# Who stores the summed rows and who fetches the last columns in layer 1 of a two-layer graph network

## The chip, the cores and the metric

The kernel runs on one core of a Trainium2 chip. A core has five engines with instruction streams of their own: TensorE (PE), VectorE (DVE), ScalarE (ACT), GpSimd (POOL) and SyncE (SP). SyncE computes nothing; it, ScalarE and GpSimd issue the transfers (DMAs), which run on 16 shared transfer engines. The metric is the device time of one execution in microseconds (us); less is better.

## The reference

Two layers over a graph of 12,500 nodes with 256 features and 200,000 edges, the edges sorted by their target `dst`. Layer 0 is an attention of four heads over 16 projected features each; layer 1 is a mean over the neighbours:

```python
msgs = x[src]                                                   # 200,000 rows of 256 floats
summed = jax.ops.segment_sum(msgs, dst, num_segments=num_nodes)
counts = jax.ops.segment_sum(jnp.ones(...), dst, num_segments=num_nodes)
out = relu((summed / maximum(counts, 1.0)) @ W_l.T + b_l + x @ W_r.T) + x
```

Each layer ends in a layer normalisation of its input plus its output. The change is in the `x[src]` and `segment_sum` of layer 1.

## The kernel before

The edges are laid over the 128 partitions, 1564 consecutive edges on each, and are worked through in 46 chunks of 34 columns (`C = 34`, `NCH = 46`). A column is one edge per partition, so 128 rows of the node table `x1` (1 KB each), which lie anywhere in DRAM.

Layer 1's edge stage has three slots in SBUF (`slot1[0..2]`, part of `sb_big`), so chunk c lies in slot c mod 3, and a round is three chunks (15 rounds and one chunk more). For one chunk:

1. GpSimd gathers the columns one by one (`gather_rows1`): an indirect transfer per column, 128 rows by the numbers in `idx`. It waits first until the slot's last content has been stored (`r_stored`).
2. VectorE (`sum_rows`, L1466) adds each column to a running sum per partition, which a keep mask restarts at each new target; the sums go to PSUM (`ps_V`). It begins when 24 columns have landed (`CA = 24`).
3. ScalarE copies the sums back into the slot, four columns at a time (`keep_sums`, L1053). In the first chunk of each round it also carries along one group of background work, which TensorE computes.
4. SyncE stores the slot to the DRAM tensor `rows1` (`store_rows1`): 24 columns (3072 KB, L509) as soon as they are copied, the other ten (1280 KB, L512) at the end.

One column is not gathered by GpSimd. The last column of slot 1 is fetched by SyncE row by row (`fetch_row1` and `fetch_rows`): it loads 16 byte offsets at a time from a staged line into registers (L432) and issues one copy of 1 KB per row (L435), 128 a round. The offsets were computed at the start (`row_bytes`) and are brought on one partition by a small transfer (L426). In a SyncE round (`rows1_round`) the order is: store chunk 0, background store and loads (L416, L380, L381), staging, store chunk 1, the 128 rows for the next round, store chunk 2.

Layer 0 fetches columns in the same way (SyncE the last of its second slot, ScalarE one more in every other round), 256 bytes a row, and there ScalarE already stores the results (L955). In these loops each row has two register moves ahead of its copy: one that takes the offset out of the loaded register (`snap`, L434), one that belongs to the copy itself (L435).

Of the kernel before, what the change touches and what calls it, by code (L numbers as in the profile page):

```python
# [15 lines left out]

# [32 lines left out]
def gnn_kernel(nc, x, src, dst, U, Dmat, head_w, W_l, b_l, W_r, out):  # L49
# [47 lines left out]
    with ExitStack() as ctx:  # L97
# [6 lines left out]
        def sem(name):  # L104
            return ctx.enter_context(nc.semaphore(name))
# [105 lines left out]
        row_bytes = [sb(f"row_bytes{k}", [P, n], I32) for k, n in ((0, NCH // 2), (1, NCH // S1))]  # L211
# [3 lines left out]
        row_bytes_act = sb("row_bytes_act", [P, NPAIR + 1], I32)  # L215
        stage_act = sb("stage_act", [1, P], I32)
# [54 lines left out]
        rows_counted = sem("rows_counted"); row_step = sem("row_step"); rows_known = sem("rows_known")  # L271
# [7 lines left out]
        kneg_done = sem("kneg_done"); kp_copied = sem("kp_copied"); mcar_done = sem("mcar_done"); max_done = sem("max_done")  # L279
# [22 lines left out]
        rows_scaled = sem("rows_scaled"); stage_loaded = sems("stage_loaded", 2); row_fetched = sems("row_fetched", 2)  # L302
# [13 lines left out]
        def zs_landed(s, pair, odd):  # L316
            return 16 * (C + (C - s) * odd) + 16 * (2 * (C - s) - s) * pair

# [31 lines left out]
        def _(sp):  # L350
# [71 lines left out]
            rows_at = [sp.alloc_register(f"row{k}") for k in range(RB)]  # L422

            def stage_rows(layer, i):
                with nc.allow_non_contiguous_dma(reason="a word of each partition"):
                    sp.dma_start(stage[0:1, layer, :], row_bytes[layer][:, bass.ds(i, 1)]  # L426
                                 ).then_inc(stage_loaded[layer], 16)

            def fetch_rows(layer, to, table, width):
                flat = table.rearrange("(a n) f -> a (n f)", a=1).bitcast(U8)  # L430
                for p0 in range(0, P, RB):
                    sp.load(rows_at, stage[0:1, layer, p0:p0 + RB])  # L432
                    for k in range(RB):
                        at_byte = sp.snap(rows_at[k], min_val=0, max_val=(N - 1) * 4 * width)  # L434
                        sp.dma_start(to[p0 + k:p0 + k + 1, :].bitcast(U8), flat[:, bass.ds(at_byte, 4 * width)]  # L435
                                     ).then_inc(row_fetched[layer], 16)
# [6 lines left out]
            def fetch_zx(i):  # L443
                stage_rows(0, i + 1)
                sp.wait_ge(stage_loaded[0], 16 * (i + 1))
                sp.sem_inc(gate, 1)
                wait(sp, zx_copied, i)
                sp.sem_inc(gate, 1)
                fetch_rows(0, zx[:, :], zu_rows, F)
# [3 lines left out]
            sp.wait_ge(rows_scaled, 3)  # L453
# [44 lines left out]
            def fetch_row1(i):  # L498
                sp.wait_ge(stage_loaded[1], 16 * (i + 1))
                sp.sem_inc(gate, 1)  # L500
                wait(sp, r_stored[1], 32 * i)
                sp.sem_inc(gate, 1)
                fetch_rows(1, slot1[1][:, C - 1, :], x1, D)

            def store_rows1(i, s):
                c = S1 * i + s

                sp.wait_ge(col_copied, c * NGC + CA // GC)
                sp.dma_start(edge_cols(rows1, c)[:, 0:CA, :], slot1[s][:, 0:CA, :]).then_inc(r_stored[s], 16)  # L509

                sp.wait_ge(col_copied, (c + 1) * NGC)
                sp.dma_start(edge_cols(rows1, c)[:, CA:C, :], slot1[s][:, CA:C, :]).then_inc(r_stored[s], 16)  # L512
# [12 lines left out]
            stage_rows(1, 0)  # L525
            fetch_row1(0)
# [3 lines left out]
            for k in range(S1 * NG, NCH - 2):  # L530
                store_rows1(k // S1, k % S1)
# [4 lines left out]
            for k in range(NCH - 2, NCH):  # L536
                store_rows1(k // S1, k % S1)
# [9 lines left out]
        def _(pool):  # L547
# [96 lines left out]
            def gather_rows1(i, s):  # L644
# [6 lines left out]
            rounds(pool, NCH // S1, lambda i: [gather_rows1(i, s) for s in range(S1)])  # L651
            for s in range(NCH % S1):
                gather_rows1(NCH // S1, s)
# [200 lines left out]
        def _(act):  # L854
# [59 lines left out]
            rows_at = [act.alloc_register(f"act_row{k}") for k in range(RB)]  # L914
# [6 lines left out]
            def fetch_rows(pair, first, n):  # L921
                if first == 0:
                    act.wait_ge(stage_act_loaded, 16 * (pair + 1))
                    act.sem_inc(gate, 1)
                    wait(act, zx_act_copied, pair)
                    act.sem_inc(gate, 1)
                for p0 in range(first, first + n, RB):
                    act.load(rows_at, stage_act[0:1, p0:p0 + RB])
                    for k in range(RB):
                        at_byte = act.snap(rows_at[k], min_val=0, max_val=(N - 1) * 4 * F)  # L930
                        act.dma_start(zx_act[p0 + k:p0 + k + 1, :].bitcast(U8), z_bytes[:, bass.ds(at_byte, 4 * F)]
                                      ).then_inc(act_fetched, 16)

            def weights_of_edges(i, pair, odd, with_background, last=False):
# [4 lines left out]
                for s in range(2):  # L939
# [21 lines left out]
                    if s == 1 and not last:  # L961
                        act.wait_ge(row_fetched[0], 16 * P * (i + 1))
# [5 lines left out]
            act.wait_ge(rows_scaled, 3)  # L968
# [73 lines left out]

            def keep_sums(i, s, with_background):
                c = S1 * i + s
                for g in range(NGC):
                    cols = slice(GC * g, min(GC * (g + 1), C))
                    if g < NGC - 1:
                        act.wait_ge(col_summed, c * C + GC * (g + 1) + 1)
                    else:
                        act.wait_ge(car1_saved, c + 2)  # L1050
                    width = (cols.stop - cols.start) * D
                    first_word = (g % 2) * GC * D if g < NGC - 1 else 2 * GC * D
                    act.copy(slot1[s][:, cols, :],  # L1053
                             V0[:, first_word:first_word + width].rearrange("p (c f) -> p c f", f=D)
                             ).then_inc(col_copied, 1)
                    if with_background and g <= GB:
                        background_step(1, i, g)

            rounds(act, NG, lambda i: [keep_sums(i, s, s == 0) for s in range(S1)])
# [6 lines left out]
        def _(dve):  # L1066
# [39 lines left out]
            dve.tensor_scalar(frow[:, :], Q[1][:, 0:NB], -1.0, 0.0, ALU.add, ALU.max).then_inc(row_step, 1)  # L1106
            dve.wait_ge(row_step, 1)
# [84 lines left out]
            for k, step, width in ((0, 2, F), (1, S1, D)):  # L1192
                last_cols = src_i[:, 0:NCH // step * step * C].rearrange("p (i c) -> p i c", c=step * C)[:, :, 2 * C - 1]
                dve.tensor_scalar(row_bytes[k][:, :], last_cols, float(4 * width), None, ALU.mult
                                  ).then_inc(rows_scaled, 1)
# [8 lines left out]
            def edge_chunks(i, pair, odd):  # L1204
                for s in range(2):
# [9 lines left out]
                    dve.tensor_scalar(kneg, kp, -1.0, -LOWEST, ALU.add, ALU.mult).then_inc(kneg_done, 1)  # L1215
                    dve.tensor_copy(mx[s][:, :, 0:1], mx[1 - s][:, :, C:C + 1]).then_inc(mcar_done, 1)
# [19 lines left out]
                    dve.wait_ge(kneg_done, c + 1)  # L1236
                    dve.wait_ge(mcar_done, c + 1)
# [208 lines left out]
            def sum_rows(i, s):  # L1446
# [4 lines left out]
                for j in range(C):  # L1451
                    if j == 0:
                        dve.wait_ge(r_gathered[0][s], 16 * CA * (i + 1))
                        dve.wait_ge(car1_saved, c + 1)
                    elif j == CA:
                        dve.wait_ge(r_gathered[1][s], 16 * (C - CA - (s == 1)) * (i + 1))
                    if j == C - 1 and s == 1:
                        dve.wait_ge(row_fetched[1], 16 * P * (i + 1))
# [74 lines left out]
```

## Time and profile before

| | us |
|---|---|
| time, three runs | 4517.79, 4522.81, 4532.48 (median 4522.81) |
| span of the profiled execution, its own time here | 4527.6 |
| GpSimd busy in the span | 3300.4 (73%) |
| VectorE busy | 2281.5 (50%) |
| ScalarE busy | 785.6 (17%) |
| TensorE busy | 931.8 (21%) |
| layer 1's edge stage, 2404 to 4349: busy GpSimd, VectorE, ScalarE | 1464.6, 797.7, 453.7 of 1945 |

Issuing a transfer from SyncE or ScalarE is not counted as busy, so SyncE has no row; its work is seen in the timeline, where its rows are marked SPq (ScalarE's transfers ACTq). "issue" is time in which an engine waited for nothing that the profile shows.

### The profile page before, as it was taken

Reading aid. Unit: us, or ns where it says so; the run is one execution under the profiler, and the core shown is the slowest. Engines: PE = TensorE matmul, PEld = TensorE weight load, DVE = VectorE, ACT = ScalarE, POOL = GpSimd, SP = SyncE. Lnnn points to the kernel's source line nnn. Section 1 sums busy time; section 2 is a strip of 40 time slices with the busy share of each in tenths; the row PEclk is TensorE's granted clock in tenths of the full one; section 3 lists DMA queues with packets and bytes.
Section 4 is the critical chain, followed back from the end, with each engine's and each line's share of the span. In section 5 each row is a group of like instructions: output and inputs, shape, how many; then the busy total and the mean of one; then the engine's idle time right before and its main releaser. Section 6 shows DMA issues by size and latency. Waiting matters only on the chain. (4 is left out here: it accounts for less than half of the span.)

```text
span 4527.6 us, 46280 instructions
## 1 busy us (share of the span) xinstructions
PE 931.8 (21%) x3091; PEld 613.9 (14%) x3091; DVE 2281.5 (50%) x9502; ACT 785.6 (17%) x1441; POOL 3300.4 (73%) x3493
## 2 busy tenths in 40 slices
PE   7301112111112000000293221122222221112027
PEld 7301101001001000000151110011111111001025
DVE  2107656666566666566473444344344344334348
ACT  2001101001001000000052222222222222222125
POOL 6677777777777777777565777777777777777755
PEclk6555555556556555555585555555555555555569
DMA  9803243333333322224284656666666666666769
GB/s 349 316 27 123 87 132 97 97 122 97 98 122 96 109 81 89 81 81 138 70 269 161 223 206 213 241 240 241 240 228 214 229 213 207 219 240 232 256 219 322
DMA packets 347584, 795.44 MB, mean 176 GB/s; under 512 B 94902, under 2 KB 235419, under 8 KB 317796
## 3 DMA queue, kind: packets, MB, share of 16 engines
q1 hardware_dynamic: 164706, 380.87, 23.6%
q0 software_dynamic: 137712, 276.64, 20.2%
q10 hardware_dynamic: 44818, 135.00, 7.7%
q14 instruction: 338, 2.77, 0.2%
q8 instruction: 10, 0.16, 0.0%
HBM read 420.40 MB, written 371.83 MB: 175 GB/s over the span
## 5 line engine op out<-in xcount | busy, mean ns | idle before, releaser
L575 POOL DMA_INDIRECT sb_big<-x,sb_idx x1549 | 1464.6, 946 | 502.8 <-issue 471.8
L575 POOL DMA_INDIRECT sb_big<-zu_rows,sb_idx x1531 | 1445.2, 944 | 478.4 <-issue 466.3
L1466 DVE SCALAR_TENSOR_TENSOR ps_V<-ps_V,sb_keepc,sb_big 128x256 f32<-128x256 f32 x1518 | 747.6, 493 | 132.7 <-ACT sb_big L1053 79.4
L1053 ACT COPY sb_big<-ps_V 128x1024 f32<-128x1024 f32 (+1 forms) x414 | 399.5, 966 | 1288.2 <-DVE ps_V L1466 1285.3
L762 PE MATMUL ps_T<-sb_ident,sb_xg 128*128 128x128 f32 x392 | 114.6, 390 | 2402.6 <-ACT sb_tileT L898 1225.0
L1466 DVE SCALAR_TENSOR_TENSOR ps_V<-ps_E,sb_keepc,sb_big 128x256 f32<-128x256 f32 x46 | 22.7, 492 | 1020.4 <-DMA sb_big<-x,sb_idx 981.0
L762 PEld LDWEIGHTS ps_T<-sb_ident,sb_xg 128*128 128x128 f32 x392 | 72.1, 201 | 2461.0 <-ACT sb_tileT L898 1236.2
L1272 DVE TENSOR_TENSOR_SCAN sb_big<-ps_E,sb_big 128x34 f32<-128x34 f32 x2944 | 355.3, 203 | 1.6
L1220 DVE TENSOR_TENSOR_SCAN ps_V<-ps_V,sb_big 128x34 f32<-128x34 f32 x2944 | 354.6, 206 | 0.0
L1229 DVE TENSOR_TENSOR sb_big<-ps_V,sb_big 128x2176 f32<-128x2176 f32 x46 | 111.4, 2421 | 351.3 <-DMA sb_big<-zu_rows,sb_idx 351.3
L575 POOL DMA_INDIRECT sb_hn<-rows,sb_nidx x196 | 189.5, 967 | 75.3 <-issue 53.6
L773 PE MATMUL ps_O<-sb_WT,sb_tileT 128*128 128x256 f32 x392 | 203.4, 674 | 0.0
L943 ACT ACTIVATE sb_ex_sb<-ps_E 128x136 f32<-128x136 f32 x46 | 13.0, 283 | 848.6 <-DVE ps_E L1250 848.6
L785 PE MATMUL ps_T<-sb_ident,sb_scratch 128*64 128x128 f32 x4 | 1.1, 421 | 771.5 <-DVE sb_scratch L1303 771.5
L1212 DVE COPY ps_V<-sb_keep 128x34 f32 (+1 forms) x46 | 9.4, 204 | 291.8 <-DMA sb_big<-z_at_start 276.1
L773 PE MATMUL ps_O<-sb_M,sb_tileT 128*128 128x256 f32 x392 | 133.7, 472 | 28.9 <-ACT sb_hn L904 26.3
L575 POOL DMA_INDIRECT sb_hn<-in_dst_dram,sb_frow_i x98 | 95.9, 978 | 49.6 <-issue 29.6
L1255 DVE TENSOR_TENSOR sb_big<-sb_big,ps_E 128x2176 f32<-128x2176 f32 x46 | 111.4, 2422 | 35.1 <-ACT ps_E L946 35.1
L773 PEld LDWEIGHTS ps_O<-sb_WT,sb_tileT 128*128 128x128 f32 x392 | 115.2, 324 | 81.3 <-ACT sb_tileT L898 45.5
L770 PE MATMUL ps_O<-sb_bias,sb_ones_row 1*128 1x256 f32 x196 | 119.4, 710 | 9.0 <-ACT sb_hn L904 6.5
L601 POOL DMA_INDIRECT z_at_start<-sb_big,sb_scat_i x98 | 95.0, 969 | 31.9 <-issue 31.9
L1231 DVE TENSOR_REDUCE sb_logit<-sb_big 128x136 f32<-128x2176 f32 x46 | 111.4, 2421 | 1.6
(240 smaller groups left out, 1845.7 us busy)
## 6 DMA issues: line engine op xcount, KB each, us to landing
rows<-sb_big SPq DMA_DIRECT2D x46, 3072.0 KB, 10.7
rows<-sb_big SPq DMA_DIRECT2D x46, 1280.0 KB, 13.8
rows<-sb_big ACTq DMA_DIRECT2D x46, 1224.0 KB
z_at_start<-sb_big ACTq DMA_DIRECT2D x46, 1088.0 KB, 8.7
sb_big<-z_at_start SPq DMA_DIRECT2D x46, 1088.0 KB, 5.2
sb_zx<-zu_rows SPq DMA_DIRECT2D x2816, 0.2 KB
sb_big<-x SPq DMA_DIRECT2D x1920, 1.0 KB
sb_xg<-in_x_dram SPq DMA_DIRECT2D x36, 768.0 KB, 6.2
```

What stands on the lines that cost most here:

```text
L575: pool.indirect_dma_start(to, None, table, bass.IndirectOffsetOnAxis(ap=index.bitcast(U32), axis=0), **more).then_inc(done, 16)
L601: pool.indirect_dma_start(z_at_start, bass.IndirectOffsetOnAxis(ap=scat_i[:, b:b + 1].bitcast(U32), axis=0), zu[:, b, :], None).then_inc(z ...
L762: mm = pe.transpose(T[0][:, k * P:(k + 1) * P], xg[0][:, b, k * P:(k + 1) * P], ident[:, :])
L770: pe.matmul(o, ones_row[:, :], bias[:, :], start=True, stop=False)
L773: mm = pe.matmul(o, tileT[m % 2][:, k * P:(k + 1) * P], right_of[:, k, :], start=(layer == 0 and k == 0), stop=(k == KD - 1))
L1053: act.copy(slot1[s][:, cols, :], V0[:, first_word:first_word + width].rearrange("p (c f) -> p c f", f=D)).then_inc(col_copied, 1)
L1220: ins = dve.tensor_tensor_scan(zd_full[:, :, f], kp_ps, zd[s][:, :, f], 0.0, ALU.mult, ALU.add)
L1229: dve.tensor_tensor(zd[s], zd_full, zs[s], ALU.mult).then_inc(product_done, 1)
L1231: dve.tensor_reduce(logit[:, :, :].rearrange("p h c -> p c h"), zd[s].rearrange("p c (h r) -> p c h r", r=R), AX_X, ALU.add).then_inc(zd_u ...
L1255: dve.tensor_tensor(zs4, zs4, wide, ALU.mult).then_inc(weighted, 1)
L1272: ins = dve.tensor_tensor_scan(row0[s][:, :, f], ex[:, 0, f // R, :], zs[s][:, :, f], 0.0, ALU.mult, ALU.add)
L1466: dve.scalar_tensor_tensor(out=sums_at(j), in0=before, scalar=keepc[:, j:j + 1], in1=slot1[s][:, j, :], op0=ALU.mult, op1=ALU.add).then_in ...
```

## The change

In layer 1, ScalarE now issues the two stores of each chunk, directly behind its copies, and fetches the last column of slot 2 row by row: 64 rows after chunk 0 of a round and 64 after chunk 1. SyncE no longer stores there. It fetches the last column of slot 0 (but for the first chunk and the last) and of slot 1, so 256 rows a round, and stages two lines of offsets. GpSimd gathers 33 columns of each chunk but of the first and the last. In all row fetches of both layers the offset is used in the register it was loaded to (`donate=True`), without the move ahead. Three semaphores are merged into others. The core of the diff:

```diff
+            def load_batch(words):
+                at = next(batch)
+                regs = [sp.alloc_register(f"row{at}_{k}") for k in range(RB)]
+                sp.load(regs, words)
+                return regs
...
-                    sp.load(rows_at, stage[0:1, layer, p0:p0 + RB])
+                    rows_at = load_batch(words[:, p0:p0 + RB])
                     for k in range(RB):
-                        at_byte = sp.snap(rows_at[k], min_val=0, max_val=(N - 1) * 4 * width)
+                        at_byte = sp.snap(rows_at[k], donate=True, min_val=0, max_val=(N - 1) * 4 * width)
...
             def rows1_round(i, last_background=False):
-                store_rows1(i, 0)
                 bg_store(1, i)
                 if not last_background:
                     bg_load(1, i + 1)
-                stage_rows(1, i + 1)
-                store_rows1(i, 1)
-                fetch_row1(i + 1)
-                store_rows1(i, 2)
+                for s in range(2):
+                    stage_row1(i + 1, s)
+                for s in range(2):
+                    fetch_row1(i + 1, s)
...
-                for j in range(C - 1 if s == 1 else C):
+                for j in range(C if alone else C - 1):
                     gather(slot1[s][:, j, :], x1, idx[s][:, j:j + 1], r_gathered[int(j >= CA)][s])
...
+            def fetch_row1(i, first, n):
+                if first == 0:
+                    act.wait_ge(stage_act_loaded, STAGED_ACT + 16 * (i + 1))
+                    act.sem_inc(gate, 1)
+                    wait(act, r_stored[2], 32 * i)
+                    act.sem_inc(gate, 1)
+                for p0 in range(first, first + n, RB):
+                    at = next(batch)
+                    rows_at = [act.alloc_register(f"act_row{at}_{k}") for k in range(RB)]
+                    act.load(rows_at, stage_act[0:1, p0:p0 + RB])
+                    for k in range(RB):
+                        at_byte = act.snap(rows_at[k], donate=True, min_val=0, max_val=(N - 1) * 4 * D)
+                        act.dma_start(slot1[2][p0 + k:p0 + k + 1, C - 1, :].bitcast(U8),
+                                      x1_bytes[:, bass.ds(at_byte, 4 * D)]).then_inc(row1_fetched[2], 16)
...
+                    if g == CA // GC:
+                        act.wait_ge(col_copied, c * NGC + CA // GC)
+                        act.dma_start(edge_cols(rows1, c)[:, 0:CA, :], slot1[s][:, 0:CA, :]).then_inc(r_stored[s], 16)
...
+                act.wait_ge(col_copied, (c + 1) * NGC)
+                act.dma_start(edge_cols(rows1, c)[:, CA:C, :], slot1[s][:, CA:C, :]).then_inc(r_stored[s], 16)
+                if not (isinstance(i, int) and i == NCH // S1):
+                    if s < 2:
+                        fetch_row1(i, 64 * s, 64)
+                    if s == 1:
+                        stage_row1(i + 1)
```

On SyncE, the loop over layer 1's rounds began before with the stores of chunk 0 and the background (`rows` is `rows1`, `own` and `sb_xg` belong to the background, an ISA row is a wait or a register operation; the names in brackets are the semaphores waited for):

```order
L509 ISA [waits col_copied]
L509 DMA rows<-sb_big 128x6144
L511 ISA
L512 ISA [waits col_copied]
L512 DMA rows<-sb_big 128x2560
L415 REGISTER_ALU
L416 ISA [waits bg_done1]
L416 DMA own<-sb_hn 128x7x256
L380 ISA [waits bg_done1]
L380 DMA sb_xg<-x 128x6x256
L381 ISA
L381 DMA sb_xg<-x 128x256
```

Now the loop of SyncE begins with the background, and behind two stagings the first of the two fetches of 128 rows stands at once:

```order
L424 ISA [waits bg_done1]
L424 DMA own<-sb_hn 128x7x256
L388 ISA [waits bg_done1]
L388 DMA sb_xg<-x 128x6x256
L389 ISA
L389 DMA sb_xg<-x 128x256
L511 ISA
L511 DMA sb_stage<-sb_row_bytes_0 1x128x1
L511 REGISTER_ALU
L511 DMA sb_stage<-sb_row_bytes_1 1x128x1
L515 ISA
L40 REGISTER_ALU [waits stage_loaded]
```

The stores, L509 and L512, are gone from SyncE, and of its round only the background, the stagings and 16 blocks of 16 row copies are left.

On ScalarE, the second chunk of the first round reads now (`sb_stage_act` holds the offsets for slot 2; three more pairs of load and copies like the last follow):

```order
L1082 COPY sb_big<-ps_V 128x1024 [waits col_summed] x7
L1088 DMA rows<-sb_big 128x6144 [waits col_copied]
L1082 COPY sb_big<-ps_V 128x1024 [waits col_summed]
L1082 COPY sb_big<-ps_V 128x512 [waits car1_saved]
L1093 DMA rows<-sb_big 128x2560 [waits col_copied]
L1066 TENSOR_LOAD sb_stage_act
L1069 DMA sb_big<-x 1x1024 x16
```

Before, those nine copies stood in a row with nothing between or behind them; now the stores and four blocks of row copies stand ahead of the next chunk's copies.

## Rows read from the trace of the kernel before

**Rows 1.** The page's costliest groups: GpSimd's gathers of layer 1 and layer 0.

```profile
L575 POOL DMA_INDIRECT sb_big<-x,sb_idx x1549 | 1464.6, 946 | 502.8 <-issue 471.8
L575 POOL DMA_INDIRECT sb_big<-zu_rows,sb_idx x1531 | 1445.2, 944 | 478.4 <-issue 466.3
```

**Rows 2.** Timeline (start us, length us, work) at the stage's start and end.

```profile
2403.62 0.37 SPq L380 DMA_DIRECT2D sb_xg<-x  x1
...
2404.36 0.94 POOL L575 DMA_INDIRECT sb_big<-x,sb_idx  x1 [31.07 <-DMA x<-sb_big]
...
4330.60 17.96 DVE L1466 SCALAR_TENSOR_TENSOR ps_V<-ps_V,sb_keepc,sb_big 128x256 f32<-128x256 f32 x33
```

**Rows 3.** Timeline of SyncE over one round of layer 1.

```profile
3022.39 61.17 SPq L435 DMA_DIRECT2D sb_big<-x  x128
...
3084.54 0.38 SPq L512 DMA_DIRECT2D rows<-sb_big  x1
3092.28 0.35 SPq L509 DMA_DIRECT2D rows<-sb_big  x1
...
3099.33 1.09 SPq L416 DMA_DIRECT2D own<-sb_hn  x1
3100.64 5.49 SPq L380 DMA_DIRECT2D sb_xg<-x  x1
...
3116.61 0.71 SPq L426 DMA_DIRECT2D sb_stage<-sb_row_bytes  x1
```

**Rows 4.** SyncE's row fetches: instructions by line (ns min/median/max), and eleven rows in a row.

```profile
L434 SPq MOVE  x4736: 34/34/48, 350.3 to 4218.6; - x198
L435 SPq MOVE sb_big<-x x1920: 29/29/38, 2411.2 to 4218.6; - x192
L435 SPq DMA_DIRECT2D sb_big<-x x1920: 237/241/349, 2411.3 to 4218.7; - x192
L432 SPq TENSOR_LOAD <-sb_stage x120: 1150/1230/1275, 2410.0 to 4211.3; - x120
3024.12 4.24 SPq L435 DMA_DIRECT2D sb_big<-x  x11
```

**Rows 5.** SyncE's waits in layer 1's edge stage: total us, times, longest.

```profile
SPq L509 <- ACT sb_big L1053: 308.7, 19, 42.7
SPq L512 <- ACT sb_big L1053: 152.3, 30, 10.5
SPq L502 <- DMA rows<-sb_big: 139.7, 14, 10.3
```

**Rows 6.** Timeline of SyncE in layer 0, from one fetch to the next.

```profile
800.21 25.24 SPq L435 DMA_DIRECT2D sb_zx<-zu_rows  x50
828.71 2.47 SPq L441 DMA_DIRECT2D sb_big<-z_at_start  x2
831.43 0.42 SPq L416 DMA_DIRECT2D own<-sb_hn  x1
...
837.57 0.57 SPq L426 DMA_DIRECT2D sb_stage<-sb_row_bytes  x1
845.69 63.00 SPq L435 DMA_DIRECT2D sb_zx<-zu_rows  x128
```

**Rows 7.** Timeline of layer 1's first chunk: SyncE's first fetch, ScalarE's last copy.

```profile
2411.29 61.05 SPq L435 DMA_DIRECT2D sb_big<-x  x128
...
2466.36 0.59 ACT L1053 COPY sb_big<-ps_V 128x512 f32<-128x512 f32 x1
```

**Rows 8.** Transfers issued in the stage: KB each, median us to landing.

```profile
rows<-sb_big SPq DMA_DIRECT2D x46, 1280.0 KB, 13.8
...
sb_stage<-sb_row_bytes SPq DMA_DIRECT2D x14, 0.5 KB, 8.2
```

**Rows 9.** Layer 0: a ScalarE store, SyncE's copies at 862.0 to 865.6, the store's queue.

```profile
861.23 0.41 ACTq L955 DMA_DIRECT2D rows<-sb_big  x1
L435 SPq DMA_DIRECT2D sb_zx<-zu_rows x4: 231/711/924, 862.0 to 864.6; - x4
q10 hardware_dynamic: 143, 1.25, 93.1%
```

**Rows 10.** Layer 0: ScalarE's row copies, from 828.5 to 834.4 and over 32 rows.

```profile
L931 ACTq DMA_DIRECT2D sb_zx_act<-zu_rows x15: 234/235/242, 828.4 to 834.1; - x15
827.81 15.70 ACTq L931 DMA_DIRECT2D sb_zx_act<-zu_rows  x32
```

**Rows 11.** Queue of a 3072 KB store, 3006.5 to 3014.5: packets, MB, share of 16 engines.

```profile
q1 hardware_dynamic: 128, 3.15, 102.6%
```

More of the change, by code:

```diff
@@ L15 @@
 from contextlib import ExitStack
+from itertools import count
 import concourse.bass as bass
@@ L215, in gnn_kernel @@
         row_bytes_act = sb("row_bytes_act", [P, NPAIR + 1], I32)
+        row_bytes1 = [sb(f"row_bytes1_{k}", [P, NCH // S1 + 1], I32) for k in range(S1)]
         stage_act = sb("stage_act", [1, P], I32)
@@ L317, in zs_landed, with alone @@
             return 16 * (C + (C - s) * odd) + 16 * (2 * (C - s) - s) * pair
+        def alone(i, s):
+            return s == 0 and isinstance(i, int) and i == 0
         def edge_cols(dram, c):
@@ L420, in _, with fetch_rows @@
             sp.wait_ge(zcar_loaded, 16)
[L422 to L429, printed above, removed]
+            batch = count()
+            def load_batch(words):
[3 more added lines that the diff above has]
+                return regs
+            def fetch_rows(words, to, table, width, done):
                 flat = table.rearrange("(a n) f -> a (n f)", a=1).bitcast(U8)
                 for p0 in range(0, P, RB):
-                    sp.load(rows_at, stage[0:1, layer, p0:p0 + RB])
+                    rows_at = load_batch(words[:, p0:p0 + RB])
                     for k in range(RB):
-                        at_byte = sp.snap(rows_at[k], min_val=0, max_val=(N - 1) * 4 * width)
+                        at_byte = sp.snap(rows_at[k], donate=True, min_val=0, max_val=(N - 1) * 4 * width)
                         sp.dma_start(to[p0 + k:p0 + k + 1, :].bitcast(U8), flat[:, bass.ds(at_byte, 4 * width)]
-                                     ).then_inc(row_fetched[layer], 16)
+                                     ).then_inc(done, 16)
             def load_zd(i):
@@ L443, in fetch_zx @@
             def fetch_zx(i):
-                stage_rows(0, i + 1)
-                sp.wait_ge(stage_loaded[0], 16 * (i + 1))
+                with nc.allow_non_contiguous_dma(reason="a word of each partition"):
+                    sp.dma_start(stage[0:1, 0, :], row_bytes[:, bass.ds(i + 1, 1)]).then_inc(stage_loaded, 16)
+                sp.wait_ge(stage_loaded, 16 * (i + 1))
                 sp.sem_inc(gate, 1)
@@ L495, in _, with stage_row1, fetch_row1 @@
                 sp.wait_ge(n_stored[0][s], 32 * (NG // 2))
-            def fetch_row1(i):
-                sp.wait_ge(stage_loaded[1], 16 * (i + 1))
+            def stage_row1(i, s):
+                with nc.allow_non_contiguous_dma(reason="a word of each partition"):
+                    sp.dma_start(stage[0:1, s, :], row_bytes1[s][:, bass.ds(i, 1)]).then_inc(stage_loaded, 16)
+            def fetch_row1(i, s):
+                sp.wait_ge(stage_loaded, STAGED + 16 * (2 * i + 1))
                 sp.sem_inc(gate, 1)
-                wait(sp, r_stored[1], 32 * i)
+                wait(sp, r_stored[s], 32 * i)
                 sp.sem_inc(gate, 1)
[L503 to L512, printed above, removed]
+                fetch_rows(stage[0:1, s, :], slot1[s][:, C - 1, :], x1, D, row1_fetched[s])
             def rows1_round(i, last_background=False):
-                store_rows1(i, 0)
                 bg_store(1, i)
@@ L647, in gather_rows1 @@
                 pool.sem_inc(gate, 1)
[L648 removed]
+                for j in range(C if alone else C - 1):
                     gather(slot1[s][:, j, :], x1, idx[s][:, j:j + 1], r_gathered[int(j >= CA)][s])
[L651 removed]
+            rounds(pool, NCH // S1, lambda i: [gather_rows1(i, s, alone(i, s)) for s in range(S1)])
             for s in range(NCH % S1):
[L653 removed]
+                gather_rows1(NCH // S1, s, True)
             for s in range(S1):
@@ L912, in background @@
                     background_step(layer, g, b)
-            rows_at = [act.alloc_register(f"act_row{k}") for k in range(RB)]
+            batch = count()
             z_bytes = zu_rows.rearrange("(a n) f -> a (n f)", a=1).bitcast(U8)
@@ L1041, in _, with stage_row1 @@
             node_groups(0)
+            for s in range(2):
+                act.wait_ge(n_stored[0][s], 32 * (NG // 2))
+            x1_bytes = x1.rearrange("(a n) f -> a (n f)", a=1).bitcast(U8)
+            def stage_row1(i):
+                with nc.allow_non_contiguous_dma(reason="a word of each partition"):
+                    act.dma_start(stage_act[0:1, :], row_bytes1[2][:, bass.ds(i, 1)]).then_inc(stage_act_loaded, 16)
+            def fetch_row1(i, first, n):
[5 more added lines that the diff above has]
+                for p0 in range(first, first + n, RB):
+                    at = next(batch)
+                    rows_at = [act.alloc_register(f"act_row{at}_{k}") for k in range(RB)]
+                    act.load(rows_at, stage_act[0:1, p0:p0 + RB])
[3 more added lines that the diff above has]
+                                      x1_bytes[:, bass.ds(at_byte, 4 * D)]).then_inc(row1_fetched[2], 16)
             def keep_sums(i, s, with_background):
```

59 lines of the change are left out of this document (31 added, 28 removed).

## The prediction

> **What bounds the kernel now.** I read the table of the program's lines first, for the stretch in which the change sits. In layer 1's edge stage GpSimd issues 1549 gathers of one column each; a gather is busy 946 ns and 471.8 us of its idle time are "issue" (0.305 us a gather), so one goes out every 1.251 us, and only the 31.1 us ahead of the first are a wait for data [rows 1]. The timeline puts the first gather at 2404.36 and the end of the last column's sum at 4348.56 [rows 2]: 1944.2 us, of which 1549 x 1.251 = 1937 are GpSimd's beat. A round of three chunks has 34 + 33 + 34 = 101 gathers, 126.3 us. In this stretch VectorE and ScalarE wait for it.
>
> The second view is SyncE's timeline of one round [rows 3]. Its 128 row copies take 61.17 us behind a load of words of 1.23 us [rows 4], and the view of its waits says how much of the stage it stands idle: 308.7 + 152.3 + 139.7 us are the three that count, 600.7 us over 14 rounds, 42.9 a round [rows 5]. So SyncE now works 83.4 us of 126.3. This is the number on which the change turns: SyncE is given a second fetch that is longer than its idle time.
>
> **The change, part by part.**
>
> *GpSimd.* 14 columns of slot 0 and 15 of slot 2 leave it: 29 x 1.251 = 36.3 us. A round would be 99 x 1.251 = 123.8 us. If nothing else became the bound, this is the whole gain.
>
> *SyncE, a row.* Per row it now issues a move, a second move and the copy: 34 + 29 + 241 ns, and eleven rows take 4.24 us [rows 4], so (4.24 - 0.24) / 10 = 0.400 us a row: 96 ns are gaps between the three. The change drops the first move. It is worth at least its own 34 ns and at most 66 with a third of the gaps: 4.4 to 8.4 us a fetch. I take 55 ns, 7.0 us, nearer the upper end because a gap goes with each instruction. A fetch becomes 1.23 + 61.17 - 7.0 = 55.4 us (54.0 to 58.0), two are 110.8 (108 to 116).
>
> *SyncE, between the fetches.* The loop's way back, one store and two loads of the background, now two loads of row numbers, and the wait until these have landed, which before was hidden behind two stores' waits and now stands in front of the first fetch. Layer 0 has the same sequence: from the last copy at 825.45 (800.21 + 25.24) to the first at 845.69 are 20.24 us [rows 6]. Off go the two z loads (828.71 to 831.43, 2.7) and the load of words already counted (1.3); on goes the second load of row numbers (0.57 and a gap, 0.65): 16.9. Lower end: the stage's start, where background load and row numbers alone take from 2403.62 to 2411.29 less 1.3, 6.4 [rows 2, 7], and with a way back of 3.3 [rows 6], a store and the second row numbers 11. Upper end: this stage's own rows, 7.4 for the way back (3084.92 to 3092.28), 18.0 for the background (3099.33 to 3117.32), 0.65, and 8.2 for the landing [rows 3, 8]: 34. Those lie behind 4352 KB of stores in the same queue, which leave it, so I take layer 0's 17.
>
> *SyncE beside ScalarE's stores.* The stores now come from another queue and fall into SyncE's fetches. This stage shows no row copy beside a store: all 1920 take 237 to 349 ns [rows 4]. Layer 0 does: ScalarE's store of 1224 KB is issued at 861.23, and from 862.0 to 865.6 SyncE issues 4 copies, median 711 ns, longest 924, where 0.39 us a row would give 9, while that store's queue has 93.1% of the transfer engines [rows 9]. A whole fetch there takes 63.00 us [rows 6] though its copies' floor is 13 ns lower (224 against 237); 61.17 - 1.7 = 59.5, so two stores cost 3.5 us, 1.75 each. Lower bound none: ScalarE's own copies beside SyncE's two z loads stay at 234 to 242 ns [rows 10]. Upper bound: SyncE stands still for all of a store; a 3072 KB store holds the engines at 102.6% for 8 us [rows 11], a third of that for 1280 KB. A round has six stores, one of the small ones falls between the fetches: by count 5 x 1.75 = 8.8 us, by bytes (3 x 3072 + 2 x 1280) / 1224 x 1.75 = 16.8, at a standstill 3 x 8 + 2 x 3.3 = 31. I take 15, near the bytes, because in [rows 9] the loss lasts as long as the store's data moves.
>
> The Trainium skill, DMA: Bandwidth & Descriptors, section Queues, rings and completion order, says that a transfer engine goes round the queues packet by packet. By that, one row would pass behind each of the 8 packets that an engine has of a store: as estimates 0.6 us lost for 1224 KB, where the trace shows 1.75 [rows 6, 9], and 5 us for 3072 KB; 17 us a round, and 4732 us for the kernel.
>
> *The round of SyncE*: 110.8 + 17 + 15 = 142.8 us against GpSimd's 123.8. So SyncE becomes the bound, and lateness adds up round by round.
>
> *The stage's length then.* Chunk 0's last copy ends at 2466.95 and its store lands some 13.8 us later [rows 7, 8], so the first fetch for slot 0 starts at 2481, 77 us into the stage. From there 14 rounds, less the last gap: 14 R - 17. Behind the last fetch: the row's landing, chunk 43's end and ScalarE's second half of slot 2's column, which chunk 44's copies stand behind, and two sums. ScalarE's 32 rows take 15.70 [rows 10] and a load of 1.2, less 1.8 for the moves, so 64 rows 30; 26 columns that can't run ahead 14 (26 x 0.54, from 17.96 for 33 in [rows 2]), chunk 45 18.5, the rest 4: 66. Length = 77 + 14 R - 17 + 66, against 1944.2: **difference = 14 R - 1818 us**. At R = 142.8 it is +181. It is nil at 129.9, and below 127.3 the full -36.3 comes, because then the slack between fetch and use covers the excess.
>
> *ScalarE.* It gains six stores (0.4 each) and two half fetches (30) a round. Its chain is 3 x 18.5 + 60 + 2.4 + 3 for the loop, less the 8 columns that VectorE runs ahead twice (8.6): 112 us, below 123.8. So I cost it at nothing while SyncE or GpSimd is slower. VectorE at 0.54 us a column has half of each round free.
>
> *Layer 0* loses the same moves on two engines, and VectorE one wait a chunk; it is on GpSimd's beat too (1531 gathers, 466.3 of 478.4 us idle are issue [rows 1]), so nothing. Two more small operations at the start lie in VectorE's waits: nothing.
>
> **Rivals.**
> 1. *GpSimd stays the bound.* Without loss beside the stores R = 127.8, and the gain is nearly whole: 4522.8 - 36 = 4487. For it: [rows 10], flat copies beside large loads, and that the shares between the fetches may be nearer 11. Against it: [rows 9], the very case of ScalarE's store beside SyncE's copies. It decides from R = 129.9 down.
> 2. *The loss goes by the number of stores.* R = 110.8 + 17 + 8.8 = 136.6, +94: 4617.
> 3. *SyncE nearly stands still during stores.* 24 KB per partition instead of 9.6 make each packet longer; 25 us a round, R = 152.8, +321: 4844.
> 4. *ScalarE becomes the bound*, because its copies queue behind its own 1280 KB store as SyncE's background did (3100.64 for 5.49 us [rows 3]). 112 + 2 x 5.5 = 123: about GpSimd's beat, so within 5 us of rival 1.
>
> **How the numbers follow.** Runs of this kernel differ by 0.33% (4517.79 to 4532.48), so 0.3%, 13.6 us, is about what a measurement tells from no change. Forecast with R between 139 and 149: 0.40. Rival 2 with R from 131 to 139: 0.22. Rival 3 above 149: 0.14. R within 1 us of 129.9: 0.07, no change. Rivals 1 and 4: 0.17, faster. So slower 0.76, same 0.07, faster 0.17. The predicted time is 4522.8 + 181 = 4704 us (the profiled execution spans 4527.6, 4.8 above the median, so 4709 by its own time). The likeliest case alone is 4650 to 4790. The range goes from 4505, which leaves out most of rival 1, to 4870, which takes in rival 3's price; the sum of all upper ends (R = 181) is left out, as the three would have to meet.
>
> **What the next profile would show.** Right: SyncE's idle time in the stage nearly gone, GpSimd's wait for stores of x1's rows grown to some 200 us, VectorE waiting for row copies rather than gathers; copies of 0.7 us and more in clusters behind each ScalarE store; a fetch of 60 us or more. Wrong: copies flat at 241 ns and a fetch near 55 us would be rival 1; a row still at 0.400 us would mean that the dropped move cost nothing. The prediction falls if the row's own 0.345 us or the 17 us between fetches are off by more than a tenth together with no loss at the stores.

## The result, and the profile after

| | before | after |
|---|---|---|
| time, median of 4 runs each, us | 4520.3 | 4785.7 (4771.7 to 4797.8) |
| ratio | | **1.058** (95%: 1.056 to 1.060) |
| span of the profiled execution | 4527.6 | 4769.9 |
| layer 1's edge stage, first gather to end of the last chunk's sum | 1944.2 | 2198.6 |

The change makes the kernel 5.8% slower, 265 us by the medians; 4704 us had been forecast, in a range of 4505 to 4870. The profiled executions differ by 242.3 us, and the stage holds all of it: +254.4. Ahead of the stage 13.3 us are missing, and behind it stand 180.2 us against 179.0. The start of the stage is not shown to be an effect of the change: in the runs below, all with the same layer 0, it lies anywhere between 2391 and 2419 us. The other 23 us between the profiles and the medians come from the choice of execution: the profiled one of before lies 7 above its median and that of after 16 below.

The page's costliest groups after (columns as in [rows 1]):

```profile
L577 POOL DMA_INDIRECT sb_big<-x,sb_idx x1520 | 1436.9, 945 | 727.7 <-issue 540.5
L577 POOL DMA_INDIRECT sb_big<-zu_rows,sb_idx x1531 | 1444.8, 944 | 480.4 <-issue 466.6
L1512 DVE SCALAR_TENSOR_TENSOR ps_V<-ps_V,sb_keepc,sb_big 128x256 f32<-128x256 f32 x1518 | 747.5, 492 | 1314.1 <-ACT sb_big L1082 1092.4
L1082 ACT COPY sb_big<-ps_V 128x1024 f32<-128x1024 f32 (+1 forms) x414 | 399.6, 966 | 1537.7 <-issue 1083.9
```

GpSimd issues 29 gathers less at the same 945 ns each, and yet its stage is longer: its idle time grew by 225 us beside [rows 1]. So it no longer sets the pace. VectorE stands 1092 us waiting for ScalarE's copies, and ScalarE's copies stand behind 1084 us of "issue", in which ScalarE issues its row fetches and stores and takes the loop's way back. That looks as if ScalarE were the bound; the next views tell more.

SyncE's timeline of one round (start, length, work), which answers to [rows 3], and the engine's waits in the whole stage, which answer to [rows 5]:

```profile
3065.96 0.44 SPq L424 DMA_DIRECT2D own<-sb_hn  x1
3066.62 0.49 SPq L388 DMA_DIRECT2D sb_xg<-x  x1
3067.31 2.95 SPq L389 DMA_DIRECT2D sb_xg<-x  x1
3070.41 2.03 SPq L511 DMA_DIRECT2D sb_stage<-sb_row_bytes  x2
3079.74 129.12 SPq L445 DMA_DIRECT2D sb_big<-x  x256
3211.76 0.44 SPq L424 DMA_DIRECT2D own<-sb_hn  x1
```

```profile
SPq L516 <- DMA sb_stage<-sb_row_bytes: 102.8, 14, 9.8
SPq L488 <- DMA rows<-sb_big: 42.7, 1, 42.7
SPq L537 <- DMA rows<-sb_big: 9.1, 1, 9.1
```

From background store to background store are 145.8 us. Of its 600.7 us of idle time SyncE has kept 102.8, all of it the landing of the row numbers (the two other rows are single waits ahead of and behind the rounds); it never waits for a store. Over all rounds (14 first fetches of a loop, from 2475.5 to 4391.3) the period is 147.4 us.

What became of a row copy, away from a store and beside one. This view gives the duration of the instructions of one line (ns min/median/max, first and last start) in a window of 7 us; the first is 3131 to 3138, the second 3143 to 3150, behind a ScalarE store:

```profile
L445 SPq DMA_DIRECT2D sb_big<-x x18: 237/237/272, 3130.9 to 3137.8; - x18
L445 SPq DMA_DIRECT2D sb_big<-x x7: 779/1048/1377, 3142.8 to 3149.5; - x7
```

The store's row in the timeline, and the queues in the second window (packets, MB, share of 16 engines; q10 is ScalarE's, q1 SyncE's):

```profile
3141.89 0.35 ACTq L1088 DMA_DIRECT2D rows<-sb_big  x1
```

```profile
q10 hardware_dynamic: 102, 2.51, 93.1%
q1 hardware_dynamic: 5, 0.00, 0.1%
```

While the store's 3072 KB move, seven row copies go out in place of 18. Their own packets are not slow (five take 0.1% of 16 x 7 us, under 0.2 us together); the instruction that issues them is. On this the Trainium skill, Perfetto Trace Analysis, section DMA Instruction — HWDGE (DVE, Sync), says that the span reported of such an instruction is the wait for the shared descriptor generator, its use and the push of the semaphore, and not the movement of the data; the trace agrees, with 1048 ns of issue beside packets of under 50 ns. What holds the issue up no run here shows. That it goes with the stores holds for the whole loop: of its 3584 row copies 345 take over 400 ns, and within 200 ns of 342 of these, packets of ScalarE's stores move; of the other 3239 that is so for 183.

### The profile page after: what moved, and what is told of

Its sections match the earlier page's. It is cut to its first block and busy times, and to the rows that moved or that the text cites. A ratio compares the mean times of both kernels' runs of the same rounds, so it can differ in the third digit from the quotient of the medians.

```text
span 4769.9 us, 47905 instructions
## 1 busy us (share of the span) xinstructions
PE 916.5 (19%) x3091; PEld 607.8 (13%) x3091; DVE 2282.4 (48%) x9507; ACT 784.8 (16%) x1441; POOL 3273.7 (69%) x3464
## 5 line engine op out<-in xcount | busy, mean ns | idle before, releaser
L577 POOL DMA_INDIRECT sb_big<-x,sb_idx x1520 | 1436.9, 945 | 727.7 <-issue 540.5
L775 PE MATMUL ps_O<-sb_M,sb_tileT 128*128 128x256 f32 x392 | 134.0, 473 | 28.8 <-ACT sb_hn L906 26.0
L1006 ACT ACTIVATE sb_big<-sb_hn,sb_shiftm,sb_rstd 128x256 f32<-128x256 f32 x196 | 104.7, 594 | 34.7 <-DVE sb_shiftm L1427 34.7
## 6 DMA issues: line engine op xcount, KB each, us to landing
rows<-sb_big ACTq DMA_DIRECT2D x46, 3072.0 KB, 11.1
```

What stands on the lines that cost most here:

```text
L577: pool.indirect_dma_start(to, None, table, bass.IndirectOffsetOnAxis(ap=index.bitcast(U32), axis=0), **more).then_inc(done, 16)
L775: mm = pe.matmul(o, tileT[m % 2][:, k * P:(k + 1) * P], right_of[:, k, :], start=(layer == 0 and k == 0), stop=(k == KD - 1))
L1006: done = act.activation(normed[s][:, b, :], hg[s][:, b, :], ACT.Identity, bias=shiftm[s][:, b:b + 1], scale=rstd[s][:, b:b + 1])
```

## The experiments

All are edits of the changed kernel; the diffs show the core of each, without the semaphore counts that follow from it. Each ratio is to runs of the kernel before on the same chip. That kernel's medians on the three chips used are 4519.2, 4521.9 and 4531.1 us, so times of different experiments compare to some 10 us only. Rounds and fetches are means over the loop, from the first row copy of one round to that of the next and to the round's last.

**1. Stores cut small.** Each chunk's two stores become nine.

```diff
+def store_cols(s, c, first, end):
+    for a in range(first, end, 4):
+        b = min(a + 4, end)
+        act.dma_start(edge_cols(rows1, c)[:, a:b, :], slot1[s][:, a:b, :]).then_inc(r_stored[s], 16)
...
-act.dma_start(edge_cols(rows1, c)[:, 0:CA, :], slot1[s][:, 0:CA, :]).then_inc(r_stored[s], 16)
+store_cols(s, c, 0, CA)
...
```

The first 24 columns go in six stores, the last ten are cut alike, into 4, 4 and 2.

> The changed kernel with each chunk's two stores cut into nine of at most four columns, so that a packet holds 4 KB of a partition and not 24 or 10; same bytes, same queue, same place. In the changed kernel a SyncE round is 147.4 us: 104 us of undisturbed row copies, some 27 of copies that are issued late, of which about 21 fall within 10 us behind a ScalarE store, and 17 between the fetches. Theory (SyncE is the bound, and beside a store its row copies go out one for each packet of the store, 0.92 us for 24 KB): a 4 KB packet takes 0.16 us, less than a row's 0.33, so the loss goes down to under 10 us, the round to 126 to 132 us and the time to 4485 to 4570. Rival (the loss goes with the bytes that the store moves, however they are cut): as the changed kernel, 4770 to 4800. Rival (ScalarE's chain is the bound): 21 more issues of 0.4 us a round, 8 us, so 4880 to 4910.

Measured: 4832.1 us, 1.067 (1.065 to 1.070). No theory's number. Row copies beside the cut stores are as late as before, and ScalarE's chain has become longer by its stores, which now wait too: six in 5.51 us. The view of SyncE's line beside them, 3417 to 3424, and from the timeline six of ScalarE's stores:

```profile
L446 SPq DMA_DIRECT2D sb_big<-x x8: 273/994/1127, 3417.1 to 3423.9; - x8
```

```profile
3411.67 5.51 ACTq L1076 DMA_DIRECT2D rows<-sb_big  x6
```

In the later rounds SyncE's fetches shorten (to some 121 us) while the round stays at some 148: there SyncE waits for ScalarE's part of the background (54 us in seven rounds), so ScalarE's chain sets the round. So this run had two things in it, and experiments 7 and 8 separate them.

**2. Slot 0's column back to GpSimd.** SyncE fetches slot 1's column alone.

```diff
 def alone(i, s):
-    return s == 0 and isinstance(i, int) and i == 0
+    return s == 0
...
-for s in range(2):
-    stage_row1(i + 1, s)
-for s in range(2):
-    fetch_row1(i + 1, s)
+stage_row1(i + 1, 1)
+fetch_row1(i + 1, 1)
```

> The changed kernel with slot 0's last column given back to GpSimd; SyncE fetches slot 1's only, ScalarE stores and fetches slot 2's as in the change. Theory (SyncE's two fetches are the bound): SyncE then needs some 52 + 17 + 15 = 84 us a round, GpSimd with 100 gathers 125.1, so GpSimd is the bound again and the time is 15 to 35 us below the kernel before, 4485 to 4510. Rival (ScalarE's chain of copies, stores and half fetches is the bound): stays within 40 us of the changed kernel, 4740 to 4790.

Measured: 4678.9 us, 1.035 (1.032 to 1.037). SyncE now waits 624.2 us for stores, so it is out of the way, and the kernel is still 157 us slower than before. My theory of one bound falls. ScalarE's timeline of one round shows the other:

```profile
3423.48 0.34 ACTq L1091 DMA_DIRECT2D rows<-sb_big  x1
3427.75 29.31 ACTq L1067 DMA_DIRECT2D sb_big<-x  x64
3457.17 1.01 ACT L1080 COPY sb_big<-ps_V 128x1024 f32<-128x1024 f32 x1 [34.16 <-issue]
...
3473.24 0.39 ACTq L1091 DMA_DIRECT2D rows<-sb_big  x1
3477.80 30.29 ACTq L1067 DMA_DIRECT2D sb_big<-x  x64
...
3508.83 1.01 ACT L1080 COPY sb_big<-ps_V 128x1024 f32<-128x1024 f32 x1 [35.74 <-issue]
...
3524.90 0.39 ACTq L1091 DMA_DIRECT2D rows<-sb_big  x1
3532.56 1.01 ACT L1080 COPY sb_big<-ps_V 128x1024 f32<-128x1024 f32 x1 [7.81 <-issue]
```

The round runs from the copy at 3394.52 to that at 3532.56, 138.0 us: 29.0 for the chunk with the background work, 33.7 to the next copy (4.3 from the store to the first row, where the load of words stands behind the store, 29.3 for 64 rows), 16.1 for the chunk, 35.6, 16.1 and 7.7 for the loop's way back. Each copy within a chunk waits only 1.1 us for VectorE's sums. ScalarE's chain, with VectorE's sums in it, is a bound of its own, 9 us below SyncE's.

**3. Slot 2's column back to GpSimd.** ScalarE stores but fetches nothing.

```diff
-for j in range(C if alone else C - 1):
+for j in range(C if alone or s == 2 else C - 1):
...
-    if s < 2:
-        fetch_row1(i, 64 * s, 64)
-    if s == 1:
-        stage_row1(i + 1)
```

> The changed kernel with slot 2's last column given back to GpSimd: ScalarE stores but fetches no rows, SyncE fetches both columns. Theory (SyncE is the bound, and its row copies are late only beside the stores' data): the round stays at 143 to 149 us and the time at 4730 to 4800, the tail being some 30 us shorter without ScalarE's last half fetch. Rival (ScalarE's chain is the bound): 60 us a round leave it, so GpSimd becomes the bound, 4490 to 4520. Rival (two engines that fetch rows disturb each other): the part of the loss that falls beside ScalarE's rows, 3 us a round, some 40 us in all beside the tail.

Measured: 4770.5 us, 1.055 (1.051 to 1.058), as the theory of SyncE has it. The round is 148.7 us without any row copy of ScalarE's, so two engines that fetch rows at once do not disturb each other by anything that counts (late copies are 25.7 a round here and 24.6 with ScalarE's fetches). VectorE's waits in the stage are now for SyncE's rows:

```profile
DVE ps_V L1506 <- DMA sb_big<-x: 1053.7, 25, 44.5
DVE ps_V L1506 <- DMA sb_big<-x,sb_idx: 161.1, 8, 23.7
DVE ps_V L1506 <- ACT sb_big L1082: 83.0, 67, 1.7
```

Beside the page of after, where 1092 us were waits for ScalarE, this shows how little such a row tells of the bound when two chains are nearly alike. With both chains in place VectorE waited only 170.9 us for SyncE's rows, 12 a round, near the 9 by which SyncE's chain is the longer one; the rest of the round stood with ScalarE.

**4. Row numbers a round early.** Each line of offsets is staged behind the fetch that used the last.

```diff
-for s in range(2):
-    stage_row1(i + 1, s)
 for s in range(2):
     fetch_row1(i + 1, s)
+    if not last_background:
+        stage_row1(i + 2, s)
```

> The changed kernel with each line of row numbers brought one round earlier, right behind the fetch that used the last, so that SyncE no longer waits for its landing (102.8 us of waiting in 14 rounds of the changed kernel). Theory (SyncE is the bound): the round falls by some 7 us and the time by 90 to 110 us, to 4675 to 4700. Rival (what bounds the round is on ScalarE or at the stores): SyncE waits somewhere else instead and the time stays within 20 us of the changed kernel.

Measured: 4725.2 us, 1.043 (1.040 to 1.047): 60 us off the changed kernel, between the theory's 90 to 110 and the rival's 20. The wait for the landing fell from 102.8 to 8.3 us, but the round only from 147.4 to 143.2.

**5. The move kept** ahead of SyncE's row copies in layer 1.

```diff
-at_byte = sp.snap(rows_at[k], donate=True, min_val=0, max_val=(N - 1) * 4 * width)
+at_byte = sp.snap(rows_at[k], donate=width == F, min_val=0, max_val=(N - 1) * 4 * width)
```

> The changed kernel with the register move kept ahead of each of SyncE's row copies in layer 1 (0.397 us a row as before, and not 0.330). Theory (SyncE's rows are on the path that sets the round): 256 rows x 0.067 us = 17 us a round, 14 rounds, 240 us more, so 5000 to 5050, less what the moves hide beside the stores (a quarter of the rows are late there), so not below 4960. Rival (ScalarE's chain sets the round): under 60 us more.

Measured: 4995.7 us, 1.102 (1.097 to 1.106) from two runs, some 200 more than the changed kernel; the round grows by 14.5 to 161.9 us. SyncE's rows are on the path, move by move, less the part that falls beside a store.

**6. The stores alone.** Experiments 2 and 3 together; SyncE fetches slot 1's column, ScalarE stores.

```diff
-for j in range(C if alone else C - 1):
+for j in range(C if alone or s == 2 else C - 1):
...
-if j == C - 1 and s == 0 and not (isinstance(i, int) and i in (0, NCH // S1)):
-    dve.wait_ge(row1_fetched[0], 16 * P * i)
-elif j == C - 1 and s > 0:
+if j == C - 1 and s == 1:
```

> The changed kernel with the columns of slots 0 and 2 both given back to GpSimd: ScalarE issues the stores, SyncE fetches slot 1's column alone, without the dropped move. The theory now: the change makes two chains of a round longer than GpSimd's beat, SyncE's of 147 us and, beside it, ScalarE's of 138 (seen when slot 0's column was given back: 29 for the chunk with the background, 16.5 for each other, 33 and 35 for the half fetches with what stands in front of them, 7 for the way back). With both fetches gone ScalarE needs some 70 us and SyncE 85, so GpSimd's 126.3 bounds again and the time is that of the kernel before within 12 us, 4508 to 4532. Rival (the stores' new place costs by itself): above 4540, with VectorE or GpSimd waiting for stores.

Measured: 4530.8 us beside 4531.1, 0.9995 (0.998 to 1.001). No change, as expected. So the stores' new place, the dropped moves of both layers and the merged semaphores come to nothing together, and the loss needs at least one of the two added fetches. The page has GpSimd's beat again, nearly that of [rows 1]:

```profile
L575 POOL DMA_INDIRECT sb_big<-x,sb_idx x1549 | 1464.7, 946 | 500.1 <-issue 471.7
```

SyncE's single fetch is 61.6 us there, though its rows alone are worth 51: 10 us are lost beside the stores, the dropped move has paid for them, and neither shows in the time.

**7. Slot 2 back and the numbers early.** The edits of experiments 3 and 4 together: SyncE's chain by itself.

```diff
-    if s < 2:
-        fetch_row1(i, 64 * s, 64)
...
+    if not last_background:
+        stage_row1(i + 2, s)
```

> Slot 2's column given back to GpSimd and the row numbers brought a round early: SyncE's chain alone. In the changed kernel with the numbers early the round was 143.3 us and not 140, while SyncE waited for nothing at the numbers. Theory (ScalarE's chain of 138 to 143 took over there): with ScalarE's fetches gone the round is SyncE's own, 103 us of rows, 28 beside the stores and some 10 between, 141, and the time 4655 to 4700. Rival (the gap between the fetches does not shrink, because the way back and the background's transfers are late themselves): round 145 and more, 4730 to 4770.

Measured: 4691.3 us, 1.035 (1.032 to 1.037). The round is 143.3 us: 132.2 from the first row to the last and 11.1 to the next. Beside experiment 3 (131.2 and 17.5) the gap has lost 6.4 us, of which 5.7 were the wait for the landing there, and 1.0 was given back in the fetches. It is also the round of experiment 4, so the theory that ScalarE's chain had taken over there falls. What experiment 4 is slower by, 34 us by the medians, lies for the most part behind the last row copy, where its profile has 68.3 us and this one 39.4, without ScalarE's last half fetch.

**8. The same with the stores cut small.** The edits of experiments 1 and 7 together: the cut where ScalarE has room.

```diff
+for a in range(first, end, 4):
...
-        fetch_row1(i, 64 * s, 64)
...
+        stage_row1(i + 2, s)
```

> Slot 2's column given back to GpSimd, the row numbers a round early, and each chunk's stores cut into nine of at most four columns (4 KB packets): the cut stores where SyncE's chain alone sets the round (143.2 us with whole stores, 131.5 of them the two fetches, 103 of these undisturbed). In the first run with cut stores a row copy beside a store still took some 1 us to issue, and so did ScalarE's own stores. Theory (a row copy beside a store waits in its issue, as long as that store's data moves, however it is cut): the fetches stay at 128 to 136 us and the time within 30 us of the kernel with whole stores, 4660 to 4720. Rival (one row copy for each packet of the store): the loss goes below 10 us, GpSimd's 125.1 bounds, 4500 to 4550. Rival (the loss goes by the number of stores): nine in place of two a chunk, so well above 4800.

Measured: 4686.8 us, 1.036 (1.035 to 1.038); fetches of 131.8 us beside 132.2. The line of SyncE beside a cut store, 3513 to 3520, and the queues in the same window:

```profile
L446 SPq DMA_DIRECT2D sb_big<-x x8: 240/1192/1301, 3513.0 to 3519.5; - x8
```

```profile
q10 hardware_dynamic: 604, 2.21, 85.1%
q1 hardware_dynamic: 14, 0.01, 0.4%
```

604 packets of the store in place of 102 move in the 7 us, each a sixth as large, and the row copies are as late as beside whole ones. Late copies (over 400 ns) are 28.6 a round with a median of 1038 ns, beside 27.9 of 1043 ns with whole stores. The pace of a row beside a store hangs neither on the packets' size nor on the number of stores.

**9. The same as 7 with one store a chunk**, of all 34 columns at the chunk's end.

```diff
-act.dma_start(edge_cols(rows1, c)[:, 0:CA, :], slot1[s][:, 0:CA, :]).then_inc(r_stored[s], 16)
...
-act.dma_start(edge_cols(rows1, c)[:, CA:C, :], slot1[s][:, CA:C, :]).then_inc(r_stored[s], 16)
...
+def store_cols(s, c, first, end):
+    if end == C:
+        act.dma_start(edge_cols(rows1, c), slot1[s][:, :, :]).then_inc(r_stored[s], 16)
```

> Slot 2's column given back to GpSimd, the row numbers a round early, and each chunk stored by one store of all 34 columns at its end (4352 KB) in place of two: the same bytes in half as many stores. Theory (the loss goes with the time for which the stores' data moves): fetches of 127 to 134 us, and the time within 40 us of the kernel with two stores, 4650 to 4730, since the slots come free no earlier. Rival (the loss goes by the number of stores): half of some 28 us a round less, GpSimd's beat nearly reached, 4500 to 4560.

Measured: 4708.1 us, 1.042 (1.040 to 1.044). Half as many stores do not halve the loss: 23.0 us a round beside 28.7, and part of the difference is that one store in three now moves between the fetches, which last 126.5 us with 17.9 between them. With 8, the number of stores is out; of the causes tried, the time for which their data moves is what remains.

**10. The rows split.** Slot 0's column to GpSimd as in 2; of slot 2's, ScalarE fetches 64 rows behind chunk 0 and SyncE 64 behind slot 1's.

```diff
-    if s < 2:
-        fetch_row1(i, 64 * s, 64)
+    if s == 0:
+        fetch_row1(i, 0, 64)
...
-    fetch_rows(stage[0:1, s, :], slot1[s][:, C - 1, :], x1, D, row1_fetched[s])
+    fetch_rows(stage[0:1, s - 1, :], slot1[s][:, C - 1, :], x1, D, row1_fetched[s], 64 * (s - 1))
...
-for s in range(2):
+for s in (1, 2):
     fetch_row1(i + 1, s)
```

The last argument is the first row fetched.

> The changed kernel with slot 0's column given back to GpSimd, and slot 2's column split: ScalarE fetches its first 64 rows behind chunk 0, SyncE the other 64 behind slot 1's column. GpSimd has 34 + 33 + 33 = 100 gathers a round, 125.1 us; ScalarE's chain is 138 less a half fetch of 35, so 103; SyncE's is 52.4 + 26.2 for rows, 17 between and some 16 beside the stores, so 112. Theory of the two chains: both lie under GpSimd's beat, and the time is 10 to 22 us below the kernel before, 4498 to 4512. Rival (SyncE's second half must wait for chunk 2's store and comes too late, or the stores cost more in shorter rounds): no faster than before, 4520 or more.

Measured: 4515.6 us beside 4531.1, 0.997 (0.995 to 0.999): 0.3% faster than the kernel before, which the interval bears out though it is too small to count as a change by a margin of 2%, and much faster than the changed kernel. SyncE's round has room again (192 rows in 96.6 us, then 28.5 until the next, 13 of them a wait for stores), and the period is GpSimd's 125.1 us, with no wait of GpSimd's for stores left in the rounds:

```profile
L579 POOL DMA_INDIRECT sb_big<-x,sb_idx x1534 | 1450.3, 945 | 495.5 <-issue 467.3
```

## Why the prediction came out as it did

*GpSimd, -36.3 us.* The size was right (29 gathers less at 945 ns each, and 1.251 us a gather in experiment 10, where GpSimd sets the pace) but the gain never came, since GpSimd was no longer the bound, as forecast. Its wait for stores was put at some 200 us; it is 158.1.

*SyncE's row.* Forecast 0.345 us with the dropped move at 55 ns, between 34 and 66. Measured: 0.330 us a row in the middle of a batch, 0.397 with the move kept in experiment 5, so 67 ns, one above the upper end: about the move's own 34 and a whole third of the gaps. Two undisturbed fetches are 105.0 us and not 110.8.

*Between the fetches.* Forecast 17, measured 16.0 (17.5 from the start of the last copy to that of the next first, less the copy's 0.24 and the load of words' 1.27). Layer 0's sequence came close [rows 6], and the 34 from layer 1's own rows would have been wrong, but only in part for the reason given, that those stood behind stores in SyncE's own queue. From the background store to the end of the staging the kernel before takes 16.9 us in the median round, experiment 6, where the stores are ScalarE's, 10.3, and the changed kernel 3.3. So leaving the queue is worth some 7 us, and the rest goes with where this stretch falls: in experiment 6 it starts 7.7 us behind a 3072 KB store (3461.34 to 3468.99), in the changed kernel's round shown above 17 (3048.90 to 3065.96). That the gap came out so short was in part luck.

*Beside ScalarE's stores.* This is the term that was mis-sized: forecast 15, measured 26.4 us a round. I carried layer 0's 1.75 us for 1224 KB over by bytes, which gave 16.8, and took a little less. In layer 0 a copy took 711 ns beside the store [rows 9]; here it takes 1048. The loss itself is rival 3's, priced there at 25. The Trainium skill, DMA: Bandwidth & Descriptors, section Queues, rings and completion order, has each transfer engine go round the queues packet by packet; the estimate made from that, a row behind each packet that the trace counts of the store, is 17 us a round, and packets a sixth as large should then have lifted most of the loss. The trace does not agree with that estimate: experiment 8 shows 1038 ns with small packets, and experiment 7 shows 1043 with large ones.

*The round.* 105.0 + 16.0 + 26.4 = 147.4 us, where 110.8 + 17 + 15 = 142.8 stood. The forecast's band of 139 to 149 held it partly by luck: the cheaper row took back half of what the stores cost more.

*The stage.* The first fetch of the loop starts 84.4 us into the stage (forecast 77), from there to the last row are 2045.5 us (14 R - 17 gave 1982.2), and to the end 68.7 (66). The sum 2198.6 against 2125.2: 73.4 us more, 63.3 of them from R. With the 13.3 us by which the stage started earlier and 1.2 behind it, 181 + 73.4 - 13.3 + 1.2 = 242.3.

*ScalarE.* Costed at nothing, because 112 us lay below GpSimd's beat. It cost nothing only because SyncE was slower still: the chain is 138.0 us, above GpSimd's 123.8, and would have made the kernel 3.5% slower alone (experiment 2). So this step failed. Three terms were short. The three chunks were taken as 46.9 us together (three times 18.5, less columns run ahead) and are 61.2, because the one with the background is 29.0. The kernel before showed that already: in its trace the same nine copies, with the background's between them, take 28.5 us, and I had looked at the last chunk, which has none.

```profile
3070.07 1.01 ACT L1053 COPY sb_big<-ps_V 128x1024 f32<-128x1024 f32 x1 [26.14 <-DVE ps_V L1466]
...
3097.96 0.58 ACT L1053 COPY sb_big<-ps_V 128x512 f32<-128x512 f32 x1 [0.18 <-ACT sb_hn L904]
```

A half fetch with what precedes it was 30 and is 34 to 36, since its load of words stands behind the 1280 KB store just issued: in the profile of after the 30 loads directly behind a store take 2.2 to 5.3 us, the others 1.3 for the most part. The way back was 3 and is 7.7.

*The rivals.* Rival 1, GpSimd stays the bound, is excluded by experiments 2 and 3: each chain alone is longer than its beat. Rival 2, the loss by the number of stores, falls with 8 and 9. Rival 1's price of 4487 was also mis-added: by the forecast's own formula R = 127.8 gives -28.8, so 4494. Rival 3's price of 25 us for the stores was the nearest, but its round of 152.8 has the dearer row in it. Rival 4 was right that ScalarE's chain would grow behind its own store and wrong in the size, 123 where 138 was measured; the bound is SyncE all the same. *Layer 0*: nothing shown, as forecast.

*The next profile.* SyncE's idle time did go, and late copies stand beside the stores, as forecast. VectorE was to wait for row copies rather than gathers; it waits 1092 us for ScalarE's copies and 170.9 for SyncE's rows, because ScalarE's chain, the step that failed, is nearly as long.

## What to carry to other kernels

When work is spread from one bound engine to two others, add up each receiver's round completely, from the round's most loaded part and with the loop's way back, and compare all of them with the old beat; here both were over it, and taking either back alone left the kernel 3.5 to 5.5% slower. The wait that the page names first need not belong to the longest chain (here it was the second longest), so take each chain away by itself before mending one. A large store that is issued without being waited for still costs whoever issues small transfers beside it: move the large stores or the row-wise issue, but don't put them side by side unless the issuing engine has room.

## What the runs showed of the hardware

A 1 KB row copy that takes 238 ns to issue takes some 1040 ns on SyncE while a store of ScalarE's has 85 to 93% of the transfer engines, with packets of 24 KB or of 4 KB alike; ScalarE's own further stores take as long then (414 cut stores in experiment 8: 347 ns at the 10th, 1425 at the 90th percentile). Loads did not do it where the kernel before has them: in layer 0 ScalarE's 256-byte row copies stay at 234 to 242 ns beside SyncE's two loads of 1088 KB [rows 10], with SyncE's queue at 77% of the engines:

```profile
q1 hardware_dynamic: 172, 1.36, 77.1%
```

That view is of 828.7 to 834.1 us. Whether loads of 3072 KB would hold up SyncE's 1 KB copies wasn't tried, and what holds the issue stays open.
